# Three buffers instead of two for the streamed weight slabs of a Mamba projection and a gated FFN

**Profile.** How to read it: one execution, slowest core, us unless ns; L and a number is a source line. 1 busy time by engine, 2 the same in 40 slices (tenths; PEclk the granted TensorE clock), 3 DMA queues, 4 the chain that set the end, 5 groups by cost and what they waited for, 6 DMA issues and landing times.

```text
span 5654.6 us, 68389 instructions; the slowest of 8 cores (5550.3 to 5654.6 us)
## 1 busy us (share of the span) xinstructions
PE 2892.2 (51%) x16936; PEld 1648.8 (29%) x16936; DVE 1902.9 (34%) x5737; ACT 1553.6 (27%) x4603; POOL 462.7 (8%) x1302
## 2 busy tenths in 40 slices
PE   0344545354535454404115778757543444488888
PEld 0223323232323233201003556523222221133333
DVE  0263535353535454445112232253333320011110
ACT  0141423232323232204112322342211124422221
POOL 0030303020202121200000000000000001100000
PEclk9957575757565656555557888869766765588788
DMA  9403030212121212165223132230100016632123
GB/s 143 96 1 97 9 89 20 78 27 71 31 67 31 68 31 68 51 181 158 73 73 114 60 120 90 90 75 1 30 1 1 1 28 123 81 90 79 52 64 127
DMA packets 477930, 379.98 MB, mean 67 GB/s; under 512 B 170097, under 2 KB 383217, under 8 KB 475378
## 3 DMA queue, kind: packets, MB, share of 16 engines
q1 hardware_dynamic: 435042, 331.53, 20.3%
q0 software_dynamic: 42512, 44.08, 6.1%
HBM read 390.27 MB, written 42.99 MB: 77 GB/s over the span
## 4 chain that ended last, share of the span: by engine, by line
PE 36%; DVE 22%; DMA 17%; issue 11%; ACT 8%; another core or an unknown queue 2%; DVEq 1%; ACTq 0%; SPq 0%; POOLq 0%; POOL 0%; PEldq 0%
DMA pB_ws<-B_W 5%; DMA pA_wbuf<-A_wab_scr 5%; PE pB_pk L1083 4%; PE pD_pk L1633 3%; PE pD_pk L1642 3%; PE pB_pk L1110 3%; PE pD_pk L1668 3%; DVE pA_XdTb L777 2%; DVE pA_XdT2b L782 2%; DVE pA_cvt L630 2%; DMA pA_wobuf<-A_wob_scr 2%; PE pA_pk L879 2%; PE pA_pk L556 2%; PE pA_pk L599 2%
## 5 line engine op out<-in xcount | busy, mean ns | idle before, releaser
L1026 PE MATMUL pB_pk<-sidb,pB_wtt 128*128 128x128 bf16 x512 | 118.2, 265 | 327.3 <-DVE pB_wtt L1017 248.6
L1083 PE MATMUL pB_pk<-pB_xn,pB_w1t 128*128 128x256 bf16 x2048 | 246.0, 285 | 56.9 <-DVE pB_xn L1070 53.8
L556 PE MATMUL pA_pk<-pA_xnb,pA_wbuf 128*128 128x256 bf16 x1216 | 173.4, 307 | 170.0 <-DVE pA_xnb L521 83.4
L1110 PE MATMUL pB_pk<-pB_hball,pB_w2sl 128*128 128x256 bf16 x2048 | 238.0, 277 | 24.7 <-DMA pB_w2sl<-B_w2t_scr 17.0
L1633 PE MATMUL pD_pk<-pD_xn,pD_wgl 128*128 128x512 bf16 x768 | 210.6, 424 | 43.7 <-DVE pD_xn L1615 43.7
L1083 PEld LDWEIGHTS pB_pk<-pB_xn,pB_w1t 128*128 128x128 bf16 x2048 | 193.8, 101 | 109.2 <-issue 62.5
L773 POOL TENSOR_TENSOR pA_Mb<-pA_Eb,pA_Gm 128x128 bf16<-128x128 f32 x512 | 207.3, 426 | 202.7 <-PE pA_pk L750 90.7
L811 ACT ACTIVATE pA_ybuf<-pA_pk,pA_expLT 128x64 bf16<-128x64 f32 x512 | 160.8, 314 | 214.4 <-PE pA_pk L802 189.2
L1564 PE MATMUL pD_pk<-sidb,pD_wsl 128*128 128x128 bf16 x576 | 123.8, 265 | 186.6 <-ACT pD_wst L1569 70.7
L1110 PEld LDWEIGHTS pB_pk<-pB_hball,pB_w2sl 128*128 128x128 bf16 x2048 | 189.1, 99 | 73.6 <-issue 30.6
L1642 PE MATMUL pD_pk<-pD_xn,pD_wul 128*128 128x512 bf16 x768 | 208.4, 421 | 0.0
(11 more groups left out here) (274 smaller groups left out, 5403.2 us busy)
## 6 DMA issues: line engine op xcount, KB each, us to landing
pA_wbuf<-A_wab_scr SPq DMA_DIRECT2D x144, 512.0 KB, 4.3
pB_ws<-B_W SPq DMA_DIRECT2D x128, 512.0 KB, 4.1
pB_w2sl<-B_w2t_scr SPq DMA_DIRECT2D x32, 2048.0 KB, 8.3
pA_wobuf<-A_wob_scr SPq DMA_DIRECT2D x64, 512.0 KB, 5.0
pD_wgl<-D_wgt_scr SPq DMA_DIRECT2D x96, 256.0 KB, 2.6
pD_wul<-D_wut_scr SPq DMA_DIRECT2D x96, 256.0 KB, 2.6
A_wab_scr<-A_wA POOLq DMA_DIRECT2D x1, 9216.0 KB, 93.9
xr<-x_in SPq DMA_DIRECT2D x1, 8192.0 KB, 28.3
```

What stands on the lines that cost most here:

```text
L556: mmv = P.op("pe", lambda e, kw=kw, k=k, sub=sub, pk=pk: e.matmul(pk[:, 0:tile], wbuf[kw][:, k * 256 + sub * 128: k * 256 + sub * 128 + 12 ...
L1083: mmh = P.op("pe", lambda e, k=k, fc=fc, pkh=pkh: e.matmul(pkh[:, 0:tile], w1t[:, k * FF + fc * 128:k * FF + (fc + 1) * 128], xn2[:, k * t ...
L1110: kw2=kw2: e.matmul(pko[:, 0:tile], w2sl[kw2][:, fci * 1024 + dm * 128: fci * 1024 + (dm + 1) * 128], hball[:, fc * tile:(fc + 1) * tile], ...
```

**Starting point.**

- time, median of 2 runs: 5604.97 us (5598.49 to 5611.45)
- the profiled execution's own time: 5656.17 us
- its span, slowest core (core 3): 5654.6 us
- spans of the 8 cores: 5550.3 to 5654.6 us
- PE (TensorE matmul) busy: 2892.2 us, 51%
- DVE busy: 1902.9 us, 34%
- ACT busy: 1553.6 us, 27%
- moved by DMA: 379.98 MB, mean 67 GB/s
- chain that ended last: PE 36%, DVE 22%, DMA 17%, issue 11%, ACT 8%
- of it, `pA_wbuf<-A_wab_scr` / `pA_wobuf<-A_wob_scr`: 5% / 2%

**Reference program.**

```python
x = x + _L0_attn_ref(_layernorm(x), ...)   # phase A: Mamba
x = x + _L0_ffn_ref(_layernorm(x), ...)    # phase B: ternary weights
x = x + _L1_attn_ref(_layernorm(x), ...)   # phase C: linear attention
x = x + _L1_ffn_ref(_layernorm(x), ...)    # phase D: gated FFN

def _mamba_fwd(x, norm_scale, w_in, conv_weight, conv_bias, A_log, dt_bias, w_out):
    xn = x * rsqrt(mean(x * x) + EPS) * norm_scale
    proj = xn @ w_in          # 1024 -> 4256: gate, ssm_in, dt, B, C
    ...                       # conv of 4 taps, silu, scan over 32 heads
    y = y * silu(gate)
    return residual + y @ w_out               # 2048 -> 1024

def _L1_ffn_ref(x, w_gate, w_up, w_down):     # hidden size 3072
    gate = einsum('bsd,hd->bsh', x, wg); up = einsum('bsd,hd->bsh', x, wu)
    return einsum('bsh,dh->bsd', silu(gate) * up, wd)
```

**Change tried.** The four rings of weight slabs get a third buffer each: `wbuf` and `wobuf` (4 KB per partition more for each) in phase A, `wgl` and `wul` (2 KB per partition more for each) in phase D. The loads, their sizes and their order stay as they are; a load now waits for the slab three before it, no longer for the one two before.

```diff
-    wbuf = [P.sbuf(f"wbuf{i}", [128, KC * 256], BF16) for i in range(2)]
-    wobuf = [P.sbuf(f"wobuf{i}", [128, 16 * 128], BF16) for i in range(2)]
+    wbuf = [P.sbuf(f"wbuf{i}", [128, KC * 256], BF16) for i in range(3)]
+    wobuf = [P.sbuf(f"wobuf{i}", [128, 16 * 128], BF16) for i in range(3)]
...
-    rb_w = RB(2)
-    rb_wo = RB(2)
+    rb_w = RB(3)
+    rb_wo = RB(3)
...
-    wgl = [P.sbuf(f"wgl{i}", [128, 1024], BF16) for i in range(2)]
-    wul = [P.sbuf(f"wul{i}", [128, 1024], BF16) for i in range(2)]
+    wgl = [P.sbuf(f"wgl{i}", [128, 1024], BF16) for i in range(3)]
+    wul = [P.sbuf(f"wul{i}", [128, 1024], BF16) for i in range(3)]
...
-    rb_wg = RB(2)
-    rb_wu = RB(2)
+    rb_wg = RB(3)
+    rb_wu = RB(3)
```

**Predicted.** Slab-load latency, not bandwidth, was taken to set the pace of both phase A projections. Of 238.9 us of waits about 180 us would go: 5605 - 180 = 5425 us, range 5370 to 5510 us.

**Outcome.** New time over old: 0.9725, so faster.

| | before | after |
|---|---|---|
| time, median | 5605.07 us (10 runs) | 5441.35 us (11 runs) |
| ratio after / before | | 0.9725, 95% interval 0.9689 to 0.9761 |
| the profiled execution's span | 5654.6 us (core 3) | 5431.2 us (core 6) |
| spans of the 8 cores | 5550.3 to 5654.6 us | 5382.6 to 5431.2 us |
| last matmul group of phase A starts, mean of the 8 cores | 2356.2 us | 2192.5 us |

The time fell by 2.75%, some 154 to 164 us. Each ratio is to executions of the kernel before that were timed alongside.

A forecast was written before the change was run, and what follows sets the result against it.

The forecast's parts named there:

- The main cause: Phase A projections: with two buffers a slab's landing plus matmuls, over 6 us, serves two slabs; with three, 2.1 to 2.3 us each.
- latency and not the transfer rate: Phase A projections: slabs took 4.1 us to land, one issued per 3.3 us, with DMA engines busy only 56.6%.
- The strongest way to the other side: Contention on eight cores: landing grows to 6.2 us or more, pace stays 3.3 us, about 5620 us; within 2% had 0.15.
- phase D gives nothing: Phase D: no gain, as gate matmuls waited for the layer norm alone and up matmuls for nothing.
- how much of the waiting goes: Phase A projections: three quarters of TensorE's 238.9 us idle time ended by slab landings goes, about 180 us.
- the last quarter: Phase A waits expected to stay: busier queues land later, output projection reads smaller pieces, evacuations become the next wait.
- denser projections should not lose clock: Phase A projections: the granted clock falls when TensorE idles, so denser work should lose none; no gain was counted.

**Why the prediction was right.**

**The direction and the size.** The change gave every ring of streamed weight slabs a third buffer; the two rings of phase A feed its input and output projection, those of phase D its gate and up matmuls. The forecast was 5425 us with a range of 5370 to 5510 us; 5441.35 us were measured, a ratio of 0.9725 to before. The main cause is the one it named: with two buffers per ring, a slab's cost was its latency and its matmuls divided by two. In the trace of before one turn of the ring (1.92 us of matmuls, 4.04 us to land, 0.32 us between) took 6.28 us for two slabs, while TensorE needs 1.92 us for one. With three buffers a turn took 7.37 us for three. TensorE's waits for landing slabs in phase A fell from 238.9 us (core 3) to 104.3 us (core 6), in the mean of the eight cores from 238 to 99 us. The gain moved with the ring and with nothing else: the third buffer in phase A alone gave 0.970 of the time before, in phase D alone 0.9995, in the input projection alone 0.980, and four buffers in phase A gave 0.958.

**That it is the turning of the ring, and not one more slab lying ready.** A run in which the third buffer held only the first slab of each tile gave 0.9999 (0.9933 to 1.0066), with waits of 241.7 us. So the gain comes from the extra buffer's turning with the others; as a head start it gave at most 0.7%.

**That latency and not the transfer rate was the bound.** The forecast read this from DMA engines busy 56.6% of the time in the projection before. The windows of the projection agree. Of core 3 before, the whole input projection of one tile and two stretches of it (stretch, its length, busy us of PE, PEld, DVE, ACT and POOL, granted clock, DMA share, GB/s):

```profile
475.00:538.00 63.00, 40.33 (x280) 29.66 (x280) 3.57 (x9) 12.65 (x27) 2.47 (x17) 0.85 0.58 151
483.00:505.00 22.00, 13.56 (x115) 10.68 (x115) 0.00 (x0) 5.36 (x14) 0.00 (x0) 1.00 0.60 166
505.00:516.00 11.00, 7.06 (x40) 4.87 (x37) 0.00 (x0) 1.70 (x4) 0.00 (x0) 0.69 0.51 143
```

Of core 6 after, the same projection:

```profile
455.00:502.00 47.00, 35.60 (x280) 27.45 (x280) 3.53 (x9) 13.01 (x28) 2.43 (x17) 0.94 0.73 188
464.00:482.00 18.00, 12.54 (x105) 9.78 (x106) 0.00 (x0) 4.98 (x13) 0.00 (x0) 1.00 0.81 219
482.00:502.00 20.00, 15.08 (x128) 11.85 (x127) 0.00 (x0) 5.72 (x9) 0.00 (x0) 1.00 0.86 214
```

Over the whole projection 151 GB/s became 188 GB/s, in its middle 166 became 219, with all eight cores loading. The strongest way to the other side had been contention: landing grows in step with the loads under way, to 6.2 us or more, and a slab still comes every 3.3 us. Landing grew to 5.3 us only, and a slab came every 2.46 us. In the Trainium skill, Perfetto Trace Analysis, Identifying Performance Opportunities, Optimization Strategy, "consistent bubbles" on the engine that should be saturated can mean too few buffers. The trace agrees: before the change TensorE waited 0.9 to 1.9 us for the landing ahead of six of the eight slabs between 483 and 505 us, and of 136 of the 208 slabs of phase A.

**That phase D gives nothing.** Right, for the reason given: its matmuls waited 0.0 us for slabs before and after, and the run with the third buffer there alone gave 0.9995. Each of its slabs lands in 2.6 us, the eight matmuls on one take 187.8 / 96 = 2.0 us, and gate and up alternate. So a ring is asked for a slab every 4.0 us, and landing plus matmuls over two buffers, (2.6 + 2.0) / 2 = 2.3 us, is well below that. That the profiled core's gate matmuls went from 210.6 to 187.8 us busy is the clock of that core in that execution (median matmul 435 ns before, 379 ns after): on core 0, with 379 ns in both profiles, phase D from its first gate matmul to its last down matmul took 608.4 us before and 606.6 us after.

**The step that was mis-sized: how much of the waiting goes.** The forecast took the landing near 4.1 us for the pace with three buffers, so that a slab would come every 2.1 to 2.3 us, and let three quarters of the 238.9 us go, about 180 us; that busier queues land later was only a reason for the last quarter. The landing grew to 5.3 us, a slab came every 2.46 us, and 134.6 us went, 56% (139 us in the mean of the eight cores). A part of what went turned into other waits: the gate's matmuls waited 12.6 us for ScalarE to empty their bank, with 7.0 us before on the same core. All idle time before the matmuls of both projections fell by 127 us in the mean.

**The term that was missing: the clock.** The forecast said only that denser projections should not lose clock. They gained, and this made up for most of the first error. Of the matmuls of both projections (L556, L599 and L879 together), in us:

| core | idle before them | busy | both | last output projection starts |
|---|---|---|---|---|
| 0 | 327.4 to 215.8 | 459.9 to 420.8 | -150.7 | 2350.5 to 2200.5, -150.0 |
| 3 | 339.8 to 212.9 | 474.1 to 422.5 | -178.5 | 2379.4 to 2199.2, -180.2 |
| 6 | 335.5 to 216.7 | 443.9 to 421.2 | -141.5 | 2342.3 to 2203.2, -139.1 |

Idle and busy together account for the gain of each core within 3 us, and 23 to 52 us of it are shorter matmuls; the mean of the eight cores is 127 us of idle time and 36 us of matmuls, for 164 us gained. Not all of the 36 us is clock. Matmuls that run on without a gap are shorter by themselves: with four buffers 80 of them took 9.14 us in one stretch on core 6, and five stretches of 16 take 5 x 1.91 = 9.55 us, 0.1 us more per gap. Core 0 waited for a slab 147 times before and 99 times after, so this is an estimated 5 us. The timeline of core 3 before shows how a wait costs twice:

```profile
504.78 1.03 PE L556 MATMUL pA_pk<-pA_xnb,pA_wbuf 128*128 128x256 bf16 x8 [0.24 <-DMA pA_wbuf<-A_wab_scr]
509.27 6.25 PE L599 MATMUL pA_pk<-pA_wbuf,pA_xnb 128*128 128x256 bf16 x32 [3.45 <-DMA pA_wbuf<-A_wab_scr]
517.23 1.91 PE L599 MATMUL pA_pk<-pA_wbuf,pA_xnb 128*128 128x256 bf16 x16 [1.71 <-ACT pA_sgate L610]
...
530.49 2.47 PE L599 MATMUL pA_pk<-pA_wbuf,pA_xnb 128*128 128x256 bf16 x16 [2.31 <-DMA pA_wbuf<-A_wab_scr]
534.60 3.57 PE L599 MATMUL pA_pk<-pA_wbuf,pA_xnb 128*128 128x256 bf16 x16 [1.64 <-DMA pA_wbuf<-A_wab_scr]
```

After 3.45 us idle, 32 matmuls took 6.25 us instead of 3.8, and the granted clock of that stretch (505 to 516 us) is 0.69, between its two levels of 1.2 and 2.4 GHz. The last slab, behind 2.31 and 1.64 us of idle time, took 3.57 us, near twice the 1.91 us. The length of the wait alone does not settle it. In the first tile of the same core:

```profile
235.18 5.08 PE L599 MATMUL pA_pk<-pA_wbuf,pA_xnb 128*128 128x256 bf16 x32 [2.72 <-DMA pA_wbuf<-A_wab_scr]
243.00 1.91 PE L599 MATMUL pA_pk<-pA_wbuf,pA_xnb 128*128 128x256 bf16 x16 [2.74 <-DMA pA_wbuf<-A_wab_scr]
```

Behind 2.72 us idle the matmuls were slow, behind 2.74 us they were not. After the change the clock stands at 1.00 from 464 to 502 us, and the 280 matmuls of the whole projection took 35.60 us, with 40.33 us before. The Trainium skill, TensorE: Matmul & The Clock Gate, Loop structure matters more than you think, gives a long DMA wait ahead of matmuls as what makes TensorE run cold. This trace agrees for the wait of 3.45 us.

With four buffers the busy time of the three groups fell further, to 406.8 us on core 0; with the head start alone it stayed at 461.1 us, from 459.9 us before. Busy time does not follow the waits everywhere: with the third buffer in phase A alone core 6 had waits of 96.5 us and still 446.9 us of matmuls, at a mean granted clock of 0.689, and core 0 of the same execution 422.0 us at 0.695. So a core's clock can be lower for a reason other than these waits, which no run shows, and a part of core 3's 52 us may be that: its mean clock was 0.688 before and 0.696 after. In the run with the third buffer in phase D alone, whose phase A is that of before, the cores' mean clocks were 0.697 to 0.702 and their matmuls here took 453 us in the mean, against 456 us before and 420 us after. So about 34 us of the gain stand apart from that. No run changed the clock alone.

**How far the agreement is luck.** The forecast took 180 us off the median, all of it waits. The waits gave 127 us net, and shorter matmuls, of which it had put the gain at nothing, gave 36 us. That the sum of 164 us comes within 16 us of the forecast is luck. So is the match on core 3, on which the waits had been read: 180.2 us were gained there, 52 us of them as shorter matmuls.

**What to carry to other kernels.**

In a ring of streamed weights, take one turn from the chain: landing plus matmuls plus the hand-over (the time from a buffer's last matmul to the issue of its next load, and from landing to the first matmul), divided by the number of buffers. Where that is above what the matmuls of one slab take, the matmuls wait for their slabs, and the DMA engines are well below busy, another buffer pays at most slabs (here 238, 99 and 34 us of waits with two, three and four, mean of the eight cores). Let the landing grow in the estimate: here by about 1 us for the third buffer and by 0.1 to 0.9 us for the fourth, by core. Add the matmul time that long waits cost in clock. Where no matmul waits for its slab, as in phase D, another buffer gave nothing, and a buffer that only gave a head start gave nothing that could be measured.

**What the runs showed of the hardware that I had not expected.**

- The landing of a 512 KB slab grew from 4.3 to 5.3 to 6.3 us (medians) with two, three and four buffers, on the slowest core of each profile; with four it was 5.6 and 5.8 us on cores 3 and 6. In the middle of a projection the rate was 166, 219 and 240 GB/s, with the DMA engines busy 60%, 81% and 92% of the time (four buffers on core 3; 221 GB/s and 87% on core 0). So landing grew well before the rate was reached, and with four buffers it is nearly reached.
- Some waits of 2.3 to 3.5 us between matmuls had slower matmuls behind them, for the next slab or two: 16 matmuls of 128x256 took up to 3.57 us in place of 1.91 us, and the granted clock was 0.69 in the stretch around the wait of 3.45 us. Others of that length did not, 2.74 us for one. Over phase A the matmuls of the two projections became 36 us shorter in the mean of the eight cores, some 5 us of it for another reason.
- `wobuf`, read in pieces of 256 bytes, landed later than `wbuf` at 512 bytes in every run with as many buffers for both, though both are 512 KB: 5.0 against 4.3 us, 6.2 against 5.3 us, 6.9 against 6.3 us. With three buffers for `wbuf` and two for `wobuf` the order turned, 4.9 against 5.5 us. The Trainium skill, DMA: Bandwidth & Descriptors, Specifications, gives 512 bytes as the least for line rate. The order at equal buffers agrees, but no run here changed the size of the pieces alone.
